# All score masks of common batches on VectorE, norm statistics and one sum of GAT 2 on GpSimd, and new orders on every engine, in a 16-batch graph network kernel

## The chip, the cores and the metric

The kernel runs on one core of a Trainium2 chip. A core has five engines that run side by side and meet through semaphores: TensorE (PE, matrix products into PSUM; its weight loads are shown apart as PEld), VectorE (DVE), ScalarE (ACT), GpSimd (POOL) and SyncE (SP, which here issues the transfers). Each engine works through its own list of instructions in order; an instruction that waits holds up all that stand behind it on its engine. The metric is the device time of one execution in microseconds (us), the median of several runs.

## The reference, cut to what matters

```python
x = _layernorm(x + _L0_gnn_ref(x, adj, ...))     # x: (16, 512, 128)
x = _layernorm(x + _L1_gnn_ref(x, adj, ...))
# _L0_gnn_ref, per batch of 512 nodes
out = relu(x @ mlp1_w + mlp1_b); residual = out              # 128 -> 256
out = elu(_gat(relu(out), None, W_fc, a_fc)) + residual      # GAT 1, no mask
out = relu(out @ mlp2_w + mlp2_b); residual = out            # 256 -> 128
out = relu(elu(_gat(relu(out), adj, W_hand, a_hand)) + residual)   # GAT 2, masked
# _gat: softmax over j of leaky_relu(f1_i + f2_j), times h, then elu
# _L1_gnn_ref, per batch: 8 heads of 16 channels
scores = where(adj > 0, q @ k.T / 4, -1e9); t = softmax(scores) @ v
x = _layernorm(x + t, ln1_g, ln1_b)
x = _layernorm(x + relu(x @ w1 + b1) @ w2 + b2, ln2_g, ln2_b)
```

There are 16 batches, two graph attention layers (GAT 1, GAT 2), one attention layer of 8 heads with the mask of `adj`, and four layer norms per batch, which the code numbers 0 to 3.

## The kernel before

The kernel is one program, written as one list of stage calls for each engine (`opening_rounds`, then `one_round` four times, then `closing_rounds`). The batches `at[0]` to `at[15]` overlap: in a common round batch a is in its first product, b in GAT 1, c in GAT 2, d and e in the heads' attention, f and g in the feed-forward part and the last norm. Tensors that two batches use in turn exist twice (`pair`); the side products share three PSUM banks (`SIDE`, `SIDE_AT`), the head scores have two (`sc`), and the weighted heads one (`oacc`). The order in the lists is written out by hand or by a planner; nothing reorders it later.

These are the stages that the change touches:

- `scores(b, k)`, k = 0 to 15, is one block of 128x1024 head scores on TensorE (L3200). Where `on_vector(b, k)` holds, `mask_scores(b, k)` on VectorE adds the mask `neg_heads` while it copies the block to SBUF (L2265). Where it does not, TensorE adds the mask itself with two more products against an identity (L3198). `DVE_MASKED` and `MASKED_AT` say which k those are. ScalarE then takes the exponential (L1141, `exp_scores`).
- `statistics(b, i)` on VectorE makes four `bn_stats` (L2200) and, from them, four `bn_aggr` (L2204); `inverse_deviation(b, i)` on GpSimd makes 1/sqrt(variance + eps) and the offset out of that in four small steps (L661 to L672), and ScalarE applies them (`normalise`, L1175).
- `finish_gat2(a, step)` on VectorE adds the parts of GAT 2: step 0 (L2146), step 1 a sum of two SBUF tiles (L2152), step 2 the residual (L2156).
- The opening: GpSimd clears rows of `Qs` and `Ks` (L573, L575), makes the mask `neg_T` (`column_masks`, L584) and later `neg_heads` (`head_masks`, L592). VectorE makes two attention columns of `W_hand` (`prepare_hand`, L1998 to L2016) and the row masks (`row_masks`, L2123 to L2136). Batch 0 meanwhile goes through `clamp1` (L2045), `weights1` (L2059), `normalise1` (L2068, L2070), ScalarE's `positive1` and `elu_twice1` (L1036 to L1049), GpSimd's `finish_gat1` (L613), VectorE's `residual0` (L2077) and, in GAT 2, `neighbour_max` (L2089).
- `middle_part` (L2254) on VectorE casts a part of the queries or keys to bf16.
- At the end TensorE runs `keep_busy`, products whose result nobody reads (L2986), ahead of the last batch's feed-forward part (`transpose_y1`, `feed_hidden`, `feed_out`).

Of the kernel before, what the change touches and what calls it, by code (L numbers as in the profile page):

```python
# [4617 lines left out]
```

## Time and profile before

| | |
|---|---|
| median of 3 runs | 780.64 us (780.29 to 781.15) |
| the profiled execution's own time | 780.77 us |
| its span, from the first to the last instruction | 779.0 us (1.77 us lie around it) |
| busy: PE, DVE, ACT, POOL | 94%, 85%, 84%, 59% of the span |

The busy shares are of the whole span. A matrix product's busy time includes its passage through the array, so two products that follow each other overlap in the record; how much of TensorE's stream one takes is read from the starts of neighbours.

### The profile page before, as it was taken

How to read it: one execution, taken by the hardware profiler on the slowest of the kernel's cores; microseconds unless marked ns; L12 is line 12 of the kernel's file. 1: busy time of each engine (PE TensorE's matmuls, PEld its weight loads, DVE VectorE, ACT ScalarE, POOL GpSimd, SP SyncE). 2: the span in 40 equal slices, each digit the busy share in tenths (PEclk: the TensorE clock that was granted, in tenths of full speed). 3: DMA queues.
4: the chain of work that ended last, by engine and by line, in shares of the span. 5: the costliest groups of instructions: out<-in, count | busy, mean ns of one | idle time of the engine just before them, and what ended most of it. 6: DMA issues, size and time to landing. Idle time of an engine off the chain costs nothing.

```text
span 779.0 us, 13540 instructions
## 1 busy us (share of the span) xinstructions
PE 735.5 (94%) x4285; PEld 455.7 (59%) x4321; DVE 665.3 (85%) x1567; ACT 655.5 (84%) x1147; POOL 460.5 (59%) x643
## 2 busy tenths in 40 slices
PE   7798899999999999999999999999999999999992
PEld 4566756567575756657575756666475656644331
DVE  2957699889899999999999999978988999878763
ACT  3356687989989898989989898998998899999972
POOL 8423742555747466664747476654756666676565
PEclk9999999999999999999999999999999999999995
DMA  7000303120304021030303022120301212032100
GB/s 250 25 14 14 82 1 109 43 81 4 93 2 136 15 76 48 26 85 27 96 16 109 15 64 61 33 64 15 109 1 55 69 41 56 15 82 71 41 14 27
DMA packets 36631, 42.54 MB, mean 55 GB/s; under 512 B 4160, under 2 KB 29888, under 8 KB 36288
## 3 DMA queue, kind: packets, MB, share of 16 engines
q1 hardware_dynamic: 35984, 41.11, 18.1%
q8 instruction: 40, 0.66, 0.4%
q14 instruction: 47, 0.39, 0.2%
q10 hardware_dynamic: 560, 0.40, 0.2%
HBM read 12.13 MB, written 4.19 MB: 21 GB/s over the span
## 4 chain that ended last, share of the span: by engine, by line
PE 82%; DVE 10%; issue 3%; POOL 2%; ACT 2%; POOLq 0%; ACTq 0%; DVEq 0%
PE oacc L3221 14%; PE sc L3200 13%; PE side L3077 13%; PE side L3006 9%; PE side L3132 7%; PE side L3054 6%; PE side L3095 4%; PE side L3156 3%; PE side L3044 3%; PE side L3108 2%; PE side L3255 2%; DVE probs L2265 2%; PE sc L3198 2%; PE side L3247 2%; PE side L3164 1%
## 5 line engine op out<-in xcount | busy, mean ns | idle before, releaser
L2265 DVE TENSOR_TENSOR probs<-sc,neg_heads 128x1024 f32<-128x1024 f32 x206 | 246.2, 1214 | 13.4 <-PE sc L3200 8.5
L1141 ACT ACTIVATE probs<-probs 128x1024 f32<-128x1024 f32 x206 | 213.9, 1056 | 5.4 <-DVE probs L2265 4.3
L3200 PE MATMUL sc<-Qs,Ks 99*128 99x512 bf16 x512 | 156.9, 380 | 5.0 <-issue 1.6
L3077 PE MATMUL side<-h,att 128*128 128x257 f32 x512 | 121.8, 383 | 4.3 <-ACT pos L1036 1.5
L3221 PE MATMUL oacc<-probs,v 128*32 128x512 f32 x1024 | 125.2, 599 | 0.0
L3077 PEld LDWEIGHTS side<-h,att 128*128 128x128 f32 x512 | 95.0, 190 | 29.2 <-issue 6.9
L661 POOL TENSOR_SCALAR var<-mv 128x4 f32<-128x4 f32 x64 | 15.0, 235 | 122.2 <-DVE mv L2204 120.9
L651 POOL TENSOR_TENSOR low<-low,neg_T 128x1024 f32<-128x1024 f32 x32 | 67.9, 2138 | 27.7 <-DVE low L2098 27.7
L3200 PEld LDWEIGHTS sc<-Qs,Ks 99*128 99x128 bf16 x512 | 47.2, 98 | 62.5 <-issue 21.7
L613 POOL TENSOR_TENSOR pos<-pos,neg 128x512 f32<-128x512 f32 x32 | 41.1, 1287 | 62.6 <-ACT neg L1049 62.5
L1175 ACT ACTIVATE y1n<-attn,offset,rstd 128x128 f32<-128x128 f32 x124 | 53.3, 488 | 27.4 <-POOL offset L672 27.4
L668 POOL TENSOR_TENSOR rstd<-var,minus_half 128x4 f32<-128x4 f32 x64 | 66.7, 1042 | 0.0
L3054 PE MATMUL side<-Wfc,out 128*128 128x258 f32 x256 | 65.1, 388 | 0.1
L3132 PEld LDWEIGHTS side<-h,att 128*128 128x128 f32 x512 | 61.1, 191 | 5.1 <-issue 2.5
L3132 PE MATMUL side<-h,att 128*128 128x129 f32 x512 | 62.1, 275 | 0.8 <-ACT att L1081 0.8
L3221 PEld LDWEIGHTS oacc<-probs,v 128*32 128x32 f32 x1024 | 25.7, 109 | 59.7 <-issue 53.0
L3054 PEld LDWEIGHTS side<-Wfc,out 128*128 128x128 f32 x256 | 46.6, 192 | 13.0 <-issue 2.7
L2059 DVE TENSOR_SCALAR att<-side,fac 128x512 f32<-128x512 f32 x64 | 47.6, 803 | 4.2 <-PE side L3006 4.1
L1141 ACT ACTIVATE probs<-sc 128x1024 f32<-128x1024 f32 x50 | 50.8, 1030 | 0.2
L2098 DVE SCALAR_TENSOR_TENSOR low<-side,h,low 128x512 f32<-128x512 f32 x64 | 44.1, 744 | 4.0 <-ACT low L1074 3.3
L2089 DVE CUSTOM_DVE_ANT_0 low<-side,neg_nat 128x512 f32<-128x512 f32 x64 | 40.9, 684 | 3.2 <-PE side L3006 2.9
L1036 ACT ACTIVATE pos<-side,rz 128x256 f32<-128x256 f32 x64 | 29.4, 463 | 16.2 <-DVE neg L2070 15.7
(164 smaller groups left out, 1485.4 us busy)
## 6 DMA issues: line engine op xcount, KB each, us to landing
Qs<-att SPq DMA_DIRECT2D x90, 128.0 KB, 2.4
Ks<-att SPq DMA_DIRECT2D x90, 128.0 KB, 2.4
xT<-in_x_cols_dram SPq DMA_DIRECT2D x16, 256.0 KB, 2.7
x_nat<-in_x_dram SPq DMA_DIRECT2D x16, 256.0 KB, 2.7
out_dram<-y1n SPq DMA_DIRECT2D x16, 256.0 KB, 2.0
probs<-in_adj_rows_dram SPq DMA_DIRECT2D x1, 1024.0 KB, 8.0
probs<-in_adj_cols_dram SPq DMA_DIRECT2D x1, 1024.0 KB, 10.2
Qs<-probs SPq DMA_DIRECT2D x6, 128.0 KB, 2.5
```

The costliest lines, as they stand in the source:

```text
L651: nc.gpsimd.tensor_tensor(low[p][:, 2 * h:2 * h + 2, :], low[p][:, 2 * h:2 * h + 2, :], neg_T[:, 2 * h:2 * h + 2, :], ALU.add).then_inc(S[ ...
L668: nc.gpsimd.tensor_tensor(rstd[i][p][:, :], var[i][p][:, :], minus_half[:, :], ALU.pow).then_inc(S[made][p], 1)
L1141: nc.scalar.activation(probs[:, unit % 2, s, :, :], src, ACT.Exp, scale=SCALE).then_inc(S["probs_ready"][p], 1)
L1175: last = nc.scalar.activation(dst[p][:, t, :], src[p][:, t, :], ACT.Identity, scale=rstd[i][p][:, t:t + 1], bias=offset[i][p][:, t:t + 1])
L2059: nc.vector.tensor_scalar(att[p][:, j, :], side("R_rows", a)[:, :], fac1[p][:, j, 1:2], fac1[p][:, j, 2:3], ALU.mult, ALU.max).then_inc(S[ ...
L2265: nc.vector.tensor_tensor(probs[:, unit % 2, s, :, :], sc[k % 2][:, :, :], neg_heads[:, 2 * jp:2 * jp + 2, :], ALU.add).then_inc(S["masked ...
L3006: last = nc.tensor.transpose(dst[:, t * P:(t + 1) * P], src(t), ident[:, :])
L3054: last = nc.tensor.matmul(side(f"h1_{t}", a)[:, 0:2 + H], out1[p][:, k, t * P:(t + 1) * P], Wfc[:, k, :], start=(k == 0), stop=(k == HC - 1))
L3077: last = nc.tensor.matmul(side(f"gat1_{t}", a)[:, 0:H + 1], att[p][:, j, t * P:(t + 1) * P], h1[p][:, j, 2:], start=(j == 0), stop=(j == T ...
L3132: last = nc.tensor.matmul(side(f"gat2_{i}", a)[:, k * (C + 1):(k + 1) * (C + 1)], att[p][:, j, t * P:(t + 1) * P], h2[p][:, j, 2:], start= ...
L3200: last = nc.tensor.matmul(sc[k % 2][:, i, :], Ks[p][:, g * GH + s, j * P:(j + 1) * P], Qs[p][:, g * GH + s, :], start=on_vector(b, k), sto ...
L3221: last = nc.tensor.matmul(oacc[s * STRIP:(s + 1) * STRIP, :], v[p][:, 2 * jp + i, g, s, :], probs[:, unit % 2, s, i, :], start=(jp == 0 an ...
```

## The change

The set of score blocks whose mask VectorE adds grows from 206 to 228 of 256; TensorE then makes 56 mask products and not 100. By batch, the blocks left to TensorE were 32 in batches 0 to 12 and 18 in batches 13 to 15; they are 14 and 14. For eleven batches (all but 0, 1, 13, 14 and 15, `AGGREGATED`) VectorE no longer makes the four `bn_aggr` of a norm, and GpSimd computes variance and offset from the halves that `bn_stats` leaves, in nine steps and not four. Step 1 of `finish_gat2` is on GpSimd in every batch. In the opening `prepare_hand` waits for its own two weights only and comes first, part of it moves into `row_masks`, which comes before `normalise1`; one of four clears and `neg_heads` move behind `finish_gat1` of batch 0. The lists of all engines and the assignment of PSUM banks are new.

```diff
-LN_STEPS = 4
+LN_STEPS = 9
+AGGREGATED = (0, 1, 13, 14, 15)
...
-DVE_MASKED = (0, 1, 2, 3, 4, 5, 6, 8, 9, 10, 11, 12, 13, 14)
+DVE_MASKED = (0, 1, 2, 3, 4, 5, 6, 7, 8, 9, 10, 11, 12, 13, 14, 15)
...
-            for dst, src in weights:
+            for dst, src in weights[:2]:
+                sp.dma_start(dst, src).then_inc(hand_loaded, 16)
+            for dst, src in weights[2:]:
                 sp.dma_start(dst, src).then_inc(w_loaded, 16)
...
             for p in range(2):
-                pool.wait_ge(const_set, 12 + 2 * p)
+                pool.wait_ge(const_set, 12 + p)
                 nc.gpsimd.memset(Qs[p][KP:KS, :, :], 0.0).then_inc(const_set, 1)
-                pool.wait_ge(const_set, 13 + 2 * p)
-                nc.gpsimd.memset(Ks[p][KP:KS, :, :], 1.0).then_inc(const_set, 1)
-            pool.wait_ge(const_set, 16)
+            pool.wait_ge(const_set, 14)
+            nc.gpsimd.memset(Ks[0][KP:KS, :, :], 1.0).then_inc(const_set, 1)
+            pool.wait_ge(const_set, 15)
...
+                if opening(a) and h == 1:
+                    pool.wait_ge(S["gat1_ready"][p], count("gat1_ready", a, 2))
+                    nc.gpsimd.memset(Ks[1][KP:KS, :, :], 1.0).then_inc(const_set, 1)
+                    pool.wait_ge(const_set, 16)
...
+                halves, m2 = stat[i][p], gap[i][p]
+                pool.wait_ge(S[step][p], count(step, b, T))
+                pool.sem_inc(waits_passed, 1)
+                nc.gpsimd.tensor_tensor(m2[:, :], halves[:, :, 1], halves[:, :, 4], ALU.subtract
+                                        ).then_inc(S[made][p], 1)
+                nc.gpsimd.tensor_tensor(mv[i][p][:, :, :], halves[:, :, 1:3], halves[:, :, 4:6], ALU.add
+                                        ).then_inc(S[made][p], 1)
...
+            def finish_gat2(a, step):
+                p = a[1]
+                pool.wait_ge(S["w2_ready"][p], count("w2_ready", a))
+                pool.wait_ge(S["sum2_ready"][p], count("sum2_ready", a))
+                nc.gpsimd.tensor_tensor(pos2[p], pos2[p], neg2[p], ALU.add).then_inc(S["sum2b_ready"][p], 1)
...
-                dve.wait_ge(w_loaded, W_ALL)
-                dve.wait_ge(const_set, 2)
+                dve.wait_ge(hand_loaded, W_FIRST)
                 attention_columns(Wh[:, :], a_hand_b, C)
...
-                dve.wait_ge(S[step][p], count(step, b, 2 * T, T))
-                dve.sem_inc(waits_passed, 1)
-                for t in range(T):
-                    nc.vector.bn_aggr(mv[i][p][:, t, :], stat[i][p][:, t, :]).then_inc(S[step][p], 1)
+                if aggregated(b):
+                    dve.wait_ge(S[step][p], count(step, b, T))
+                    dve.sem_inc(waits_passed, 1)
+                    for t in range(T):
+                        nc.vector.bn_aggr(mv[i][p][:, t, :], stat[i][p][:, t, :]).then_inc(whole[i][p], 1)
...
                 transpose_heads(at[15], 1)
-                keep_busy(22, neg_T[:, 0, :])
-                released("attn_ready", at[14], 2, 1)
+                keep_busy(26, neg_T[:, 0, :])
+                released("attn_ready", at[15], 2, 1)
                 transpose_y1(at[15])
-                released("attn_ready", at[15], 2, 2)
+                keep_busy(3, neg_T[:, 0, :])
+                released("y1T_copied", at[15], 1, 1)
                 feed_hidden(at[15])
-                released("attn_ready", at[15], 2, 1)
+                keep_busy(3, neg_T[:, 0, :])
+                released("hid_ready", at[15], 1, 1)
                 feed_out(at[15])
```

Three places in the order of instructions follow; line numbers in the rows of the change are its own.

**VectorE in the opening.** The rows begin with `weights1` of batch 0 before, and with `clamp1` of batch 0 in the change; `Wh`, `rows_b` and `ident` rows are `prepare_hand`, `neg_nat` to the second `neg_nat` are `row_masks`, `rz1` and `neg1` are `normalise1`. Before:

```order
L2059 TENSOR_SCALAR att_0<-side1,fac1_0 128x512 x4
L1998 ISA probs,Wh<-Wh,probs 128x128
L1998 ISA Wh 128x1
L1998 ISA probs,Wh<-Wh,probs 128x128
L1998 ISA Wh 128x1
L2013 TENSOR_TENSOR rows_b<-rows_b 128x128
L2014 TENSOR_REDUCE probs<-ident 128x8
L2016 COPY probs<-probs 128x128
L2068 RECIPROCAL rz1_0<-side0 128x1
L2070 TENSOR_SCALAR neg1_0<-side0,rz1_0 128x256
```

In the change:

```order
L2105 TENSOR_SCALAR fac1_0<-fac1_0 128x4
L2119 TENSOR_SCALAR att_0<-side2,fac1_0 128x512 x4
L2183 TENSOR_REDUCE probs<-ident 128x8
L2185 COPY probs<-probs 128x128
L2189 TENSOR_SCALAR neg_nat<-probs 128x2048
L2192 TENSOR_REDUCE row_count<-neg_nat 128x4
L2194 TENSOR_SCALAR empty<-row_count 128x4
L2197 TENSOR_SCALAR occupied<-empty 128x4
L2200 TENSOR_SCALAR neg_empty<-empty 128x4
L2202 TENSOR_SCALAR neg_nat<-neg_nat,occupied 128x512 x4
L2128 RECIPROCAL rz1_0<-side1 128x1
L2130 TENSOR_SCALAR neg1_0<-side1,rz1_0 128x256
```

The columns of `W_hand` have moved ahead of `clamp1`, and the whole of `row_masks` now stands between `weights1` and `normalise1`.

**GpSimd in the opening.** The rows run from the clears of `Qs` and `Ks` to the first row of batch 0's terms of GAT 2 (`s2_0`). Before:

```order
L573 MEMSET Qs_0 3x4096
L575 MEMSET Ks_0 3x4096
L573 MEMSET Qs_1 3x4096
L575 MEMSET Ks_1 3x4096
L584 TENSOR_SCALAR neg_T<-probs 128x2048
L613 TENSOR_TENSOR pos1_0<-pos1_0,neg1_0 128x512 x2
L623 TENSOR_TENSOR s2_0<-h2_0,fmax2_0 128x4
```

In the change:

```order
L590 MEMSET Qs_0 3x4096
L590 MEMSET Qs_1 3x4096
L592 MEMSET Ks_0 3x4096
L601 TENSOR_SCALAR neg_T<-probs 128x2048
L630 TENSOR_TENSOR pos1_0<-pos1_0,neg1_0 128x512 x2
L635 MEMSET Ks_1 3x4096
L609 TENSOR_TENSOR neg_heads<-neg_T,occupied_b 128x2048
L644 TENSOR_TENSOR s2_0<-h2_0,fmax2_0 128x4
```

The last clear and `neg_heads` have moved between batch 0's `finish_gat1` and its terms of GAT 2.

**TensorE in the first common round.** The rows are those around the last block of scores of the older of two batches in the heads' attention (`Qs_1`). Before:

```order
L3221 MATMUL oacc<-probs,v_1 32x512 x8
L3198 MATMUL sc1<-neg_heads,ident_bf 128x512
L3200 MATMUL sc1<-Qs_1,Ks_1 128x512
L3198 MATMUL sc1<-neg_heads,ident_bf 128x512
L3200 MATMUL sc1<-Qs_1,Ks_1 128x512
L3006 MATMUL side2<-ident,fac1_0 128x128 x4
L3054 MATMUL side0<-Wfc,out1_1 128x258 x2
```

In the change (L3266 is the score product, L3198 there is GAT 2's weighted sum):

```order
L3266 MATMUL sc0<-Qs_1,Ks_1 128x512 x2
L3198 MATMUL side1<-h2_1,att_1 128x129 x8
L3266 MATMUL sc1<-Qs_1,Ks_1 128x512 x2
L3198 MATMUL side2<-h2_1,att_1 128x129 x8
L3287 MATMUL oacc<-probs,v_1 32x512 x8
L3143 MATMUL side1<-h1_0,att_0 128x257 x4
```

The two mask products of this block are gone, and other side products stand around it.

## Rows read from the trace of the kernel before

**Rows 1.** The page: span, and busy time of each engine.

```profile
span 779.0 us, 13540 instructions
PE 735.5 (94%) x4285; PEld 455.7 (59%) x4321; DVE 665.3 (85%) x1567; ACT 655.5 (84%) x1147; POOL 460.5 (59%) x643
```

**Rows 2.** By stretch: length; PE, PEld, DVE, ACT, POOL busy (instructions); granted clock; DMA.

```profile
329.12:372.79 43.67, 43.45 (x262) 27.83 (x263) 41.36 (x97) 40.63 (x73) 27.26 (x40) 1.00 0.19 56
...
700.00:720.00 20.00, 19.39 (x118) 8.38 (x112) 16.21 (x42) 19.69 (x34) 12.96 (x19) 1.00 0.23 65
760.00:780.00 20.00, 3.90 (x14) 2.50 (x14) 7.26 (x36) 3.99 (x8) 10.18 (x17) 0.57 0.07 26
```

**Rows 3.** Instructions in order of time, TensorE in a common round.

```profile
385.45 0.38 PE L3198 MATMUL sc<-neg_heads,ident_bf 128*128 128x512 bf16 x1
385.67 0.38 PE L3200 MATMUL sc<-Qs,Ks 99*128 99x512 bf16 x1
...
387.20 1.05 PE L3255 MATMUL side<-M,y1T 128*128 128x128 f32 x8
```

**Rows 4.** Groups by line and form in that round (329.12 to 372.79), VectorE.

```profile
L2265 DVE TENSOR_TENSOR probs<-sc,neg_heads 128x1024 f32<-128x1024 f32 x14 | 16.7, 1213 | 0.3 <-PE sc L3200 0.2
L2254 DVE CAST att<-low 128x512 bf16<-128x512 f32 x3 | 3.0, 989 | 0.1
L2204 DVE BATCH_NORM_AGGREGATE mv<-stat 128x2 f32<-128x6 f32 x16 | 1.5, 158 | 0.6
L2152 DVE TENSOR_TENSOR pos<-pos,neg 128x512 f32<-128x512 f32 x1 | 0.7, 681 | 0.0
```

**Rows 5.** The same for GpSimd and ScalarE.

```profile
L661 POOL TENSOR_SCALAR var<-mv 128x4 f32<-128x4 f32 x4 | 0.9, 235 | 7.0 <-DVE mv L2204 7.0
...
L672 POOL TENSOR_TENSOR offset<-offset,rstd 128x4 f32<-128x4 f32 x4 | 0.8, 201 | 0.3
...
L1175 ACT ACTIVATE y1n<-attn,offset,rstd 128x128 f32<-128x128 f32 x8 | 3.4, 485 | 2.1 <-POOL offset L672 2.1
```

**Rows 6.** Instructions in order of time, VectorE in the opening.

```profile
15.17 3.03 DVE L2045 TENSOR_SCALAR fac<-fac 128x4 f32<-128x4 f32 x1 [0.75 <-ACT fac L1028]
...
27.39 0.17 DVE L2068 RECIPROCAL rz<-side 128x1 f32<-128x1 f32 x1
...
31.29 2.19 DVE L2123 TENSOR_SCALAR neg_nat<-probs 128x2048 bf16<-128x2048 int32 x1
...
35.84 0.99 DVE L2128 TENSOR_SCALAR empty<-row_count 128x4 f32<-128x4 f32 x1
...
38.31 0.16 DVE L2025 TENSOR_REDUCE local<-h 128x1 f32<-128x4 f32 x1
...
40.28 0.69 DVE L2077 SCALAR_TENSOR_TENSOR out<-side,out 128x512 f32<-128x512 f32 x1 [0.70 <-PE side L3006]
40.89 0.16 DVE L2045 TENSOR_SCALAR fac<-fac 128x4 f32<-128x4 f32 x1
...
46.85 0.69 DVE L2089 CUSTOM_DVE_ANT_0 low<-side,neg_nat 128x512 f32<-128x512 f32 x1 [0.28 <-PE side L3006]
...
80.81 2.82 DVE L2254 CAST probs<-low 128x512 bf16<-128x512 f32 x2
```

**Rows 7.** The same, GpSimd in the opening.

```profile
14.67 3.51 POOL L575 MEMSET Ks<- 3x4096 bf16 x1
20.16 7.12 POOL L584 TENSOR_SCALAR neg_T<-probs 128x2048 bf16<-128x2048 int32 x1 [1.99 <-DMA probs<-in_adj_cols_dram]
31.13 1.26 POOL L613 TENSOR_TENSOR pos<-pos,neg 128x512 f32<-128x512 f32 x1 [3.85 <-ACT neg L1049]
35.54 1.26 POOL L613 TENSOR_TENSOR pos<-pos,neg 128x512 f32<-128x512 f32 x1 [3.14 <-ACT neg L1049]
...
78.94 4.06 POOL L592 TENSOR_TENSOR neg_heads<-neg_T,occupied_b 128x2048 bf16<-128x2048 bf16 x1
```

**Rows 8.** The same, TensorE at the end.

```profile
763.92 2.05 PE L3255 MATMUL side<-M,y1T 128*128 128x128 f32 x8 [0.87 <-ACT y1T L1191]
```

More of the change, by code:

```diff
@@ L208, in gnn_kernel @@
         rstd = [pair(f"rstd{i}", [P, T]) for i in range(4)]
-        offset = [pair(f"offset{i}", [P, T]) if i in ACT_NORMS else None for i in range(4)]
+        gap = [pair(f"gap{i}", [P, T]) for i in range(4)]
+        offset = [pair(f"offset{i}", [P, T]) for i in range(4)]
         first_parts = (probs[:, 1, 0:2, :, :].rearrange("p a b n -> p (a b) n")[:, 0:3, :].bitcast(BF16)
@@ L249, in gnn_kernel @@
         last_weighted = sem("last_weighted")
+        whole = [[sem(f"whole{i}_{p}") for p in range(2)] for i in range(4)]
         waits_passed = sem("waits_passed")
@@ L338, in opening, with aggregated, aggregated_so_far @@
             return b[0] == 0 and b[1] == 0
+        def aggregated(b):
+            return 2 * b[0] + b[1] in AGGREGATED
+        def aggregated_so_far(b):
+            return sum(n % 2 == b[1] and n <= 2 * b[0] + b[1] for n in AGGREGATED)
         def last(b):
@@ new lines, in inverse_deviation @@
+                nc.gpsimd.tensor_tensor(var[i][p][:, :], m2[:, :], m2[:, :], ALU.mult).then_inc(S[made][p], 1)
+                pool.wait_ge(S[made][p], count(made, b, LN_STEPS, 3))
+                nc.gpsimd.tensor_scalar(var[i][p][:, :], var[i][p][:, :], C / 4.0, C * EPS, ALU.mult, ALU.add
+                                        ).then_inc(S[made][p], 1)
+                nc.gpsimd.tensor_scalar(offset[i][p][:, :], mv[i][p][:, :, 0], -0.5 * C ** 0.5, None, ALU.mult
+                                        ).then_inc(S[made][p], 1)
@@ L2870, in closing_rounds @@
-                neighbour_max(at[14], 1)
+                row_maxima(at[13])
+                arguments2(at[14], 0)
                 mask_scores(at[12], 12)
-                mask_scores(at[12], 13)
-                row_maxima(at[13])
+                clamp1(at[15])
+                arguments2(at[14], 1)
+                arguments2(at[14], 2)
+                arguments2(at[14], 3)
                 weights1(at[15], 0)
@@ L3582, in opening_rounds @@
+                released("arg2_ready", at[3], 4, 4)
+                feed_out(at[0])
+                scores(at[1], 12)
+                scores(at[1], 13)
+                attend_heads(at[1], 1, 1)
+                released("h1_copied", at[5], 4, 2)
+                attend1(at[4], 0, 0)
+                released("y2_ready", at[0], 1, 1)
+                attend2(at[3], 0, 0)
+                attend2(at[3], 0, 1)
+                released("att1_ready", at[4], 4, 4)
                 project_v(at[2])
-                scores(at[1], 13)
@@ L3760, in opening_rounds @@
+                released("attn_ready", at[2], 2, 2)
                 project2(at[5], 0)
@@ new lines, in opening_rounds @@
+                released("out1_ready", at[7], 2, 2)
+                feed_out(at[2])
+                row_scores(at[4], ((at[3], 11), (at[3], 12),))
+                scores(at[3], 13)
+                released("h1_copied", at[7], 4, 1)
+                rows_of_factors1(at[6])
+                scores(at[3], 14)
+                released("hid_ready", at[2], 1, 1)
+                attend2(at[5], 0, 0)
+                attend2(at[5], 0, 1)
+                scores(at[3], 15)
+                released("y2_ready", at[2], 1, 1)
@@ L3885, in one_round @@
                 feed_hidden(f)
-                for read, value in last_reader(c, ("out1_ready", a, 2, 1)):
+                for read, value in last_reader(a, ("arg2_ready", c, 4, 4)):
                     pe.wait_ge(read, value)
-                rows_of_terms2(c, 0)
+                project1(a, 0)
+                scores(e, 12)
+                for read, value in last_reader(f, ("out1_ready", a, 2, 2)):
+                    pe.wait_ge(read, value)
+                feed_out(f)
+                row_scores(d, ((e, 11), (e, 12)))
@@ L3974, in one_round @@
                 hidden2(b, 0)
[L3975 to L3976 removed]
+                for read, value in last_reader(d, ("res1_ready", b, 2, 2)):
+                    pe.wait_ge(read, value)
+                project_v(d)
+                hidden2(b, 1)
+                for read, value in last_reader(c, ("attn_ready", e, 2, 2)):
+                    pe.wait_ge(read, value)
+                transpose_x1(c)
+                scores(d, 6)
@@ new lines, in one_round @@
+                scores(d, 7)
+                for read, value in last_reader(b, ("out2_ready", b, 1, 1)):
+                    pe.wait_ge(read, value)
+                project2(b, 0)
+                for read, value in last_reader(b, ("x1T_copied", c, 1, 1)):
+                    pe.wait_ge(read, value)
+                project2(b, 1)
+                for read, value in last_reader(a, ("v_copied", d, 1, 1)):
+                    pe.wait_ge(read, value)
+                project1(a, 3)
+                for read, value in last_reader(b, ("h2_copied", b, 2, 1)):
+                    pe.wait_ge(read, value)
@@ L3984, in closing_rounds @@
+                scores(d, 8)
+                for read, value in last_reader(a, ("fmax2_ready", b, 4, 4)):
+                    pe.wait_ge(read, value)
+                rows_of_f1(a)
             def closing_rounds():
+                released("rest_ready", at[9], 2, 2)
+                hidden1(at[12], 0)
                 scores(at[8], 9)
+                released("rest_ready", at[9], 2, 1)
+                hidden1(at[12], 1)
                 scores(at[8], 10)
-                released("out2_ready", at[10], 1, 1)
@@ new lines, in closing_rounds @@
+                scores(at[10], 5)
+                attend1(at[12], 3, 1)
+                released("pos1_ready", at[12], 4, 2)
+                transpose_heads(at[9], 0)
+                released("pos1_ready", at[12], 4, 3)
+                transpose_heads(at[9], 1)
+                scores(at[10], 6)
+                attend_heads(at[10], 0, 0)
+                attend_heads(at[10], 0, 1)
+                released("attn_ready", at[9], 2, 1)
+                feed_out(at[8])
+                released("pos1_ready", at[12], 4, 4)
```

3253 lines of the change are left out of this document (1607 added, 1646 removed), and 96 rows, old and new, of tables (MASKED_AT, SIDE, SIDE_AT).

## The prediction

> **What bounds the kernel now.** I read the page first. TensorE is busy for 94% of the span, VectorE for 85%, ScalarE for 84% and GpSimd for 59% [rows 1]. Such shares mix stages, so I turned to the busy time by stretch, taking one common round, from one block's start to the same block's start a round later [rows 2]. There TensorE has 43.45 of 43.67 us, VectorE 41.36, ScalarE 40.63 and GpSimd 27.26. The reader is to see that three engines are nearly full at once: TensorE's stream sets the round, VectorE has 2.31 us in which it isn't busy, ScalarE 3.04. A saving on TensorE counts only as far as the other two can follow.
>
> It differs at the ends. From 700 to 720 us ScalarE is busy for 19.69 of 20 us and VectorE for 16.21; there ScalarE sets the pace. In the last stretch all engines are mostly idle and the granted clock is 0.57 of full, that is, partly at the lower of TensorE's two levels (1.2 and 2.4 GHz) [rows 2]: one chain through the last batch. In the opening the instructions in order of time [rows 6, 7] show long steps that are no work: they end with an instruction of another engine.
>
> **The mask products.** In the order of time a mask product starts at 385.45 us and the next product at 385.67 [rows 3], so one takes 0.22 us of TensorE's stream (0.218 over many such pairs is what I use). 44 go. Of these 36 belong to batches 0 to 12, where TensorE sets the pace: 36 x 0.218 = 7.85 us. The 8 of batches 13 to 15 lie where ScalarE does, and I count them as nothing; the bound is another 1.7 us. In a common round two blocks, four products, go: 43.67 - 0.87 = 42.80.
>
> **What VectorE pays for that.** Fourteen masks take 16.7 us in a round, 1.19 each; two more are +2.39. Sixteen `bn_aggr` take 1.5 us off, the sum of GAT 2 0.7 [rows 4]: 41.36 + 2.39 - 1.5 - 0.7 = 41.55. Of its 2.31 us not busy 0.6 stood before the `bn_aggr` and goes with them [rows 4]. If the other 1.71 stay, VectorE needs 43.26; if they were waits for TensorE, only 41.55. The target 42.80 lies between these, nearer to 43.26; I take it, since at 42.80 VectorE would be no fuller (97%) than TensorE is now (99%).
>
> **What GpSimd pays.** Per common round it gets the sum, 1.26 us (its row for the like of GAT 1 [rows 7]), and five more small steps in each of four norms. Such steps take 0.20 and 0.24 us [rows 5]; 4 x 5 x 0.22 = 4.4. So 27.26 + 1.26 + 4.4 = 32.9 of 42.8 us, 77%. It doesn't become the bound. But a norm's result comes later: 1.1 us more on GpSimd, less (1.5 + 0.6)/4 = 0.5 on VectorE, +0.6. ScalarE already waits 2.1 us in the round for such a result [rows 5]. I count nothing for it, as ScalarE at 40.6 us has the room; the bound above stands with the rivals.
>
> VectorE's casts take 0.99 us each in the round [rows 4], and one pair in the opening takes 2.82 us, until just after GpSimd's `neg_heads` ends at 78.94 + 4.06 = 83.0 [rows 6, 7]. So such a cast waits while GpSimd works, and a fuller GpSimd makes it wait more: at most 3 x 0.99 x (77/62 - 1) = +0.7 per round. The Trainium skill (Perfetto Trace Analysis, Optimizing Scalar/DVE Operations) goes further: the two share a read port, so that moving work between them "might not help"; by that rule the 0.7 is due in full. I take 0, since the two-input sum that leaves VectorE needs the same memory.
>
> **The opening.** Batch 0 leads. `clamp1` starts at 15.17 and ends at 18.20 us, when GpSimd's fourth clear ends (14.67 + 3.51 = 18.18) [rows 6, 7]. With three clears ahead of it, it runs at once, 3.0 us earlier. The columns of `W_hand` leave this path too, for a place ahead of `clamp1`; I count that as nothing, since the row masks, which take their place, wait for a landing anyway (next). But `row_masks` now comes before `normalise1`. It can't start before the adjacency has landed; GpSimd's `neg_T` shows that landing, 20.16 us [rows 7]. Its step `empty` took 0.99 us and ended at 36.83 with a GpSimd sum (35.54 + 1.26 = 36.80), so it waits for a running GpSimd instruction, as `clamp1` did. In the change it comes 35.84 - 31.29 = 4.55 us after the start, at about 24.7, and must wait for `neg_T`'s end at 27.28. What follows `empty` takes 38.31 - 36.83 = 1.48 us, so `normalise1` starts at 28.8 where it started at 27.39 [rows 6]: 1.4 us later.
>
> After it, the 7 us of row masks (31.29 to 38.31) are gone. GpSimd's second sum of batch 0 ended at 36.80 [rows 7]; it moves to 38.2 by the late start, and back to 36.0 if ScalarE's copies of batch 1, which now stand ahead, gave their 2.2 us. With 1.2 us for the transposes the second half of `residual0` starts at 37.2 to 39.4 and not at 40.28 [rows 6]: 0.9 to 3.1 us earlier. On the other side GpSimd now clears for 3.5 us and makes `neg_heads` for 4.06 right behind that sum, and `clamp1` of batch 1 came 4.1 us behind the sum (40.89 against 36.80) [rows 6, 7], where the clear ends and `neg_heads` starts. If it comes just too late it waits for 4.1 us, and TensorE's next product of batch 0 stands behind it in the list: the gain turns into a loss of 1.0. So up to `neighbour_max` (46.85 before [rows 6]) it is -3.1 to +1.0; I take -1.2, about the middle, since nothing says on which side the clamp falls.
>
> Then `neg_heads` is gone from 78.94, which held the casts until 83.0: -2.0 of the 2.2 us (a cast's own time stays). The sum of GAT 2 lies on the chains of batches 0 and 1: 1.26 on GpSimd for 0.68 on VectorE, +0.6 each, +1.2. The opening: -1.2 - 2.0 + 1.2 = -2.0.
>
> **The end.** `feed_out` of the last batch takes 2.05 us for eight products [rows 8], the same eight 1.05 in a common round [rows 3]: it runs at the lower clock after a pause of TensorE. Three idle products now stand before each of the last two stages, inside ScalarE's copies. -1.0; between 0 and -1.2.
>
> **The sum.** -7.85 - 2.0 - 1.0 = -10.85. The profiled execution has a span of 779.0 and 1.77 us around it (780.77, 0.13 above the median): 768.15 + 1.77 = **769.9 us**. Its own range is 766 to 773.5.
>
> **Rivals.**
> - *VectorE becomes the bound.* For: 43.26 us if its gaps stay. Against: part of them are waits for TensorE. Then a round gives 0.41 and not 0.87 us, 3.7 and not 7.85 in all: 774.1; with the casts' 0.7 on top, up to 781. I take 775.
> - *The row masks stand behind `neg_T`.* `neg_nat` (31.29, 2.19 us) ran while a GpSimd sum ran until 32.39 [rows 6, 7]; it either wasn't held or was held for 1.1 us and ran in the other 1.1. Both it and `neg_T` are released by the same landing. If `neg_T` comes first, `normalise1` starts 4.7 us later than I said: 27.28 + 4.55 + 0.16 + 1.48 = 33.5. With the clamp's loss the opening's first part is +5.7 and not -1.2: 776.8. The Trainium skill (SBUF — State Buffer, Who interferes with whom) has it so: a `tensor_scalar` from SBUF to SBUF can take both ports and then blocks for a whole GpSimd instruction. The row allows it and doesn't prove it.
> - *Slower: ScalarE stands in the norms.* The place is `normalise` in ScalarE's list, ahead of the exponentials. If the 0.6 us by which a norm is later is felt in two of four norms, ScalarE needs 40.65 + 3.04 + 1.2 = 44.9 us per round, 1.2 over the old one; for the eleven batches with the new steps +13.2 in place of -7.85. Span 779.0 + 13.2 - 3.0 = 789.2, time 791. It decides as soon as ScalarE's time not busy stays above 3.0 us. Against it: the 2.1 us of waits cost TensorE nothing now.
> - *Better.* The clamp comes in time (-3.1 for -1.2), and the 1.7 us of the last batches count: 766.3; with a shorter wait or two in the new ends 765.
>
> **How the numbers follow.** Chances: forecast 0.48, VectorE 0.20, row masks 0.10, slower 0.10, better 0.12. The range 764 to 778 leaves out the slower case, the upper end of the VectorE case and a tail below. A measurement of this kernel tells some 0.2% (1.6 us) from no change. Of the VectorE and row-mask cases together a small part ends at 779 to 782, or beyond: faster 0.84, same 0.05, slower 0.11.
>
> **What would show it.** Right: a common round of 42.8 us, 16 masks in it, VectorE's `bn_aggr` only in five batches; the first `clamp1` at 0.2 us; `empty` ending with `neg_T` near 27.3; `neighbour_max` between 43.7 and 47.9; the last eight products in 1.1 us. Wrong: a round near 43.3 with VectorE without gaps; `neg_nat` ending at 28 or later; ScalarE waiting for `offset` by more than 3 us a round. New waits in the closing rounds, which I have not costed edit by edit, would show as TensorE idle between 600 and 750 us.

## The result, and the profile after

The changed kernel takes 785.50 us (median of 4 runs, 784.12 to 786.15); the kernel before, measured beside it, 780.46 (778.85 to 781.15). The ratio is 1.0070, with an interval of 1.0036 to 1.0104: it is slower by about 5 us, where 769.9 was forecast, and lies outside the range of 764 to 778. The profiled execution took 784.12 us with a span of 782.3. In the experiments below, single runs of the kernel before spread from 774.9 to 784.0 us, so the ratios and their intervals count there, and the round, which a profiled execution repeats, more than either. The page of the changed kernel:

```profile
span 782.3 us, 13534 instructions
PE 735.6 (94%) x4271; PEld 450.2 (58%) x4287; DVE 664.6 (85%) x1397; ACT 653.5 (84%) x1147; POOL 525.3 (67%) x879
```

Beside [rows 1] GpSimd is busy for 65 us more; the other engines have changed by at most 5.5. Busy time by stretch (columns as in [rows 2]), for a common round and one stretch of the opening:

```profile
341.50:385.07 43.57, 43.39 (x260) 27.41 (x260) 41.25 (x82) 40.54 (x73) 32.58 (x60) 1.00 0.17 50
20.00:40.00 20.00, 11.04 (x45) 9.06 (x43) 12.11 (x19) 5.12 (x10) 11.92 (x4) 0.77 0.02 8
```

The round takes 43.57 us and not 42.80, although the mask products are gone: of 0.87 us only 0.10 arrived. VectorE's 41.25 is close to the 41.55 that the forecast summed, GpSimd's 32.58 to its 32.9. What TensorE waits for is read from the chain that ended last (start, length, what):

```profile
378.98 0.89 PE side L3072 x8
...
379.89 2.42 ACT low L1139 x4
...
382.38 0.51 ACT fac L1093 x2
...
382.91 1.19 DVE fac L2105
384.10 0.17 issue
384.27 0.75 DVE low L2158
385.02 0.04 issue
385.07 1.14 PE side L3120 x4
```

Before, this chain stayed on TensorE for the whole round. Now it leaves it once in each round: ScalarE's four `low_branch2` of GAT 2 (L1139) and its factors of GAT 1 (L1093), then `clamp1` (L2105), then the last `arguments2` (L2158), and only then can TensorE's projection (L3120) write the bank that `arguments2` reads. The instructions there in order of time:

```profile
382.20 2.13 POOL L672 TENSOR_TENSOR low<-low,neg_T 128x1024 f32<-128x1024 f32 x1 [0.21 <-DVE low L2158]
...
382.91 1.45 DVE L2105 TENSOR_SCALAR fac<-fac 128x4 f32<-128x4 f32 x1
...
384.27 0.74 DVE L2158 SCALAR_TENSOR_TENSOR low<-side,h,low 128x512 f32<-128x512 f32 x1
...
385.06 0.52 PEld L3120 LDWEIGHTS side<-Wfc,out 128*128 128x128 f32 x3 [1.01 <-DVE low L2158]
385.07 0.70 PE L3120 MATMUL side<-Wfc,out 128*128 128x258 f32 x2 [0.18 <-DVE low L2158]
```

TensorE's weight loads stand 1.01 us for `arguments2`. Its products show only 0.18 us, since the two ahead of them are recorded with 1.02 us where they take 0.86 of the stream.

`clamp1` is a minimum over four elements per partition. Unhindered it takes 0.16 us (it did in every common round before); here it takes 1.45 and ends at 384.36, when GpSimd's `mask_arguments2` (L672, called `mask_attention` in the expectations below), a sum from 382.20, has ended at 384.33. The new order has put it between the third and the fourth `arguments2`, while before it stood ahead of all four; and the second `arguments2` is what releases that GpSimd sum. So the two meet in every common round. The clamps of six other batches behind the opening are held too and take 0.53 to 1.66 us.

In the opening, VectorE:

```profile
19.38 1.23 DVE L2189 TENSOR_SCALAR neg_nat<-probs 128x2048 bf16<-128x2048 int32 x1 [0.28 <-DMA probs<-in_adj_cols_dram]
...
22.96 4.63 DVE L2194 TENSOR_SCALAR empty<-row_count 128x4 f32<-128x4 f32 x1
...
29.08 0.17 DVE L2128 RECIPROCAL rz<-side 128x1 f32<-128x1 f32 x1
...
40.24 0.69 DVE L2137 SCALAR_TENSOR_TENSOR out<-side,out 128x512 f32<-128x512 f32 x1 [0.16 <-PE side L3072]
...
42.19 3.65 DVE L2105 TENSOR_SCALAR fac<-fac 128x4 f32<-128x4 f32 x1 [0.75 <-ACT fac L1093]
...
49.30 0.69 DVE L2149 CUSTOM_DVE_ANT_0 low<-side,neg_nat 128x512 f32<-128x512 f32 x1 [0.40 <-issue]
```

and GpSimd, `neg_T` and `neg_heads`:

```profile
19.45 8.13 POOL L601 TENSOR_SCALAR neg_T<-probs 128x2048 bf16<-128x2048 int32 x1 [4.84 <-DMA probs<-in_adj_cols_dram]
...
41.76 4.05 POOL L609 TENSOR_TENSOR neg_heads<-neg_T,occupied_b 128x2048 bf16<-128x2048 bf16 x1
```

`empty` ends at 27.59 with `neg_T` (27.58), as forecast; the `clamp1` of batch 1 came 0.43 us after `neg_heads` had begun and ended with it at 45.8. `neighbour_max` of batch 0 starts at 49.30 (46.85 before [rows 6]).

### The profile page after: what moved, and what is told of

Same layout as the page of the kernel before. It is cut to its first block, busy times and chain, and to the rows that moved or that the text cites. A ratio compares the mean times of both kernels' runs of the same rounds, so it can differ in the third digit from the quotient of the medians.

```text
span 782.3 us, 13534 instructions
## 1 busy us (share of the span) xinstructions
PE 735.6 (94%) x4271; PEld 450.2 (58%) x4287; DVE 664.6 (85%) x1397; ACT 653.5 (84%) x1147; POOL 525.3 (67%) x879
## 4 chain that ended last, share of the span: by engine, by line
PE 72%; DVE 12%; ACT 8%; issue 3%; DMA 2%; POOL 2%; SPq 0%; POOLq 0%; ACTq 0%; DVEq 0%
PE side L3143 14%; PE oacc L3287 11%; PE sc L3266 11%; PE side L3072 9%; PE side L3198 6%; PE side L3120 5%; PE side L3161 3%; PE side L3222 3%; ACT low L1139 3%; DVE probs L2328 2%; PE side L3110 2%; DVE low L2158 2%; ACT probs L1206 2%; PE side L3174 2%; DVE fac L2105 2%
## 5 line engine op out<-in xcount | busy, mean ns | idle before, releaser
L2328 DVE TENSOR_TENSOR probs<-sc,neg_heads 128x1024 f32<-128x1024 f32 x228 | 271.6, 1214 | 19.8 <-PE sc L3266 17.2
L1206 ACT ACTIVATE probs<-probs 128x1024 f32<-128x1024 f32 x228 | 234.5, 1056 | 5.9 <-DVE probs L2328 5.8
L3266 PE MATMUL sc<-Qs,Ks 99*128 99x512 bf16 x512 | 153.9, 380 | 5.3 <-DVE probs L2328 3.5
L3143 PE MATMUL side<-h,att 128*128 128x257 f32 x512 | 123.9, 387 | 8.6 <-ACT pos L1101 6.2
L3266 PEld LDWEIGHTS sc<-Qs,Ks 99*128 99x128 bf16 x512 | 45.7, 98 | 72.4 <-issue 32.0
L672 POOL TENSOR_TENSOR low<-low,neg_T 128x1024 f32<-128x1024 f32 x32 | 68.0, 2135 | 23.3 <-DVE low L2158 23.3
L3120 PE MATMUL side<-Wfc,out 128*128 128x258 f32 x256 | 67.2, 389 | 2.1 <-DVE low L2158 1.5
L630 POOL TENSOR_TENSOR pos<-pos,neg 128x512 f32<-128x512 f32 x32 | 40.7, 1280 | 36.6 <-ACT neg L1114 36.4
L3198 PEld LDWEIGHTS side<-h,att 128*128 128x128 f32 x512 | 60.7, 191 | 6.3 <-issue 3.1
L3198 PE MATMUL side<-h,att 128*128 128x129 f32 x512 | 62.4, 276 | 0.1
L3120 PEld LDWEIGHTS side<-Wfc,out 128*128 128x128 f32 x256 | 46.2, 191 | 24.7 <-DVE low L2158 7.0
L725 POOL TENSOR_TENSOR pos<-pos,neg 128x512 f32<-128x512 f32 x16 | 20.4, 1275 | 58.9 <-ACT neg L1166 47.0
L712 POOL TENSOR_TENSOR var<-var,minus_half 128x4 f32<-128x4 f32 x44 | 47.8, 1086 | 3.4
L2158 DVE SCALAR_TENSOR_TENSOR low<-side,h,low 128x512 f32<-128x512 f32 x64 | 44.7, 743 | 3.6 <-ACT low L1139 3.3
L1139 ACT ACTIVATE low<-side,f2s 128x512 f32<-128x512 f32 x64 | 39.3, 689 | 4.5 <-PE side L3072 4.4
```

The lines of the kernel that those rows point to most:

```text
L672: nc.gpsimd.tensor_tensor(low[p][:, 2 * h:2 * h + 2, :], low[p][:, 2 * h:2 * h + 2, :], neg_T[:, 2 * h:2 * h + 2, :], ALU.add).then_inc(S[ ...
L1139: nc.scalar.activation(low[p][:, j, :], side("R2_rows", a)[:, :], ACT.Identity, bias=f2s[p][:, j:j + 1]).then_inc(S["low2_ready"][p], 1)
L1206: nc.scalar.activation(probs[:, unit % 2, s, :, :], src, ACT.Exp, scale=SCALE).then_inc(S["probs_ready"][p], 1)
L2158: nc.vector.scalar_tensor_tensor(low[p][:, j, :], side("R1_rows", a)[:, :], h2[p][:, j, 1:2], low[p][:, j, :], ALU.add, ALU.max).then_inc( ...
L2328: nc.vector.tensor_tensor(probs[:, unit % 2, s, :, :], sc[k % 2][:, :, :], neg_heads[:, 2 * jp:2 * jp + 2, :], ALU.add).then_inc(S["masked ...
L3120: last = nc.tensor.matmul(side(f"h1_{t}", a)[:, 0:2 + H], out1[p][:, k, t * P:(t + 1) * P], Wfc[:, k, :], start=(k == 0), stop=(k == HC - 1))
```

## The experiments

Each kernel was timed against the kernel before on the same chip.

**Is it the held clamp, or is VectorE full?** Three kernels change the clamp alone, one takes other work off GpSimd and gives it to VectorE.

`clamp_behind`, in the common round:

```diff
-                clamp1(b)
                 arguments2(c, 3)
+                clamp1(b)
```

> The changed kernel with one swap in the four common rounds alone: clamp1(b) stands one place later on VectorE, behind the last arguments2(c, 3). Theory (clamp1, which takes 0.16 us when nothing holds it, is held for 1.3 us in each common round by GpSimd's mask_attention, and the last arguments2, for whose bank TensorE waits, stands behind it): arguments2 starts 1.3 us earlier, a common round falls from 43.57 to 42.7 to 43.0 us, the time by 2.0 to 3.5 us. Rival (VectorE is full: 41.25 us busy and the rest short waits of its own): the round stays at 43.4 to 43.57, the time within 0.7 us of the changed kernel.

Measured: 782.57 us, ratio 1.0021 (0.9994 to 1.0047); round 42.92. `arguments2` no longer waits, TensorE gets 0.65 us a round back, and the time falls as expected; the span falls by 2.6 us, four times 0.65. The clamp itself is still held (1.00 us), but nobody waits for it there:

```profile
382.11 1.00 DVE L2105 TENSOR_SCALAR fac<-fac 128x4 f32<-128x4 f32 x1
...
383.48 1.03 PE L3120 MATMUL side<-Wfc,out 128*128 128x258 f32 x4
```

The opening has the same order as in the changed kernel and went otherwise in this execution: `neg_T` began at 19.34, ahead of VectorE's `neg_nat`, which was then held to its end.

```profile
19.41 8.12 DVE L2189 TENSOR_SCALAR neg_nat<-probs 128x2048 bf16<-128x2048 int32 x1
```

That is the rival *The row masks stand behind `neg_T`*. `normalise1` began at 31.54 us and not at 29.08. The clamp of batch 1 then came at the end of the clear (44.14), ahead of `neg_heads` (44.22), and took 0.24 us; `neighbour_max` of batch 0 began at 49.36, as late as in the changed kernel (49.30). Which of the two instructions starts first after the landing isn't fixed by the lists.

`clamp_columns`, in every batch (the waits on `clamp1_ready` count four per batch):

```diff
-                nc.vector.tensor_scalar(fac1[p][:, :, 0], fac1[p][:, :, 0], FACTOR_LIMIT, None, ALU.min
-                                        ).then_inc(S["clamp1_ready"][p], 1)
+                for t in range(T):
+                    nc.vector.tensor_scalar(fac1[p][:, t, 0:1], fac1[p][:, t, 0:1], FACTOR_LIMIT, None, ALU.min
+                                            ).then_inc(S["clamp1_ready"][p], 1)
```

> The changed kernel with clamp1 as four instructions of one column each (128x1) and not one of four columns, in all batches, at the same places; columns of one element per partition ran beside GpSimd unheld in this trace (shift, 0.14 us under the clear of Ks). Theory (the held clamp is what eats the gain): each clamp1 takes under 0.5 us, the common round 42.7 to 43.0, neighbour_max of batch 0 at 46 to 47 us and not 49.3, the time down by 5 to 9 us, to 776 to 780. Rival (VectorE full): round above 43.4, time down by at most 3 us, all of it in the opening. If the single columns are held as well, nothing changes and the form says nothing.

Measured: 775.78 us, ratio 0.9934 (0.9908 to 0.9960), span 773.0. In order of time:

```profile
333.82 4.23 POOL L672 TENSOR_TENSOR low<-low,neg_T 128x1024 f32<-128x1024 f32 x2 [0.21 <-DVE low L2159]
...
334.53 0.34 DVE L2106 TENSOR_SCALAR fac<-fac 128x1 f32<-128x1 f32 x4
...
334.78 0.74 DVE L2159 SCALAR_TENSOR_TENSOR low<-side,h,low 128x512 f32<-128x512 f32 x1
```

and the round by stretch:

```profile
293.56:336.34 42.78, 42.78 (x261) 27.56 (x259) 40.40 (x85) 40.54 (x73) 32.56 (x61) 1.00 0.21 60
```

The four single columns run beside the same GpSimd sum unheld, 0.34 us together. The round is 42.78 us where the forecast had 42.80, and TensorE is busy in all of it. `neighbour_max` of batch 0 starts at 46.60. Only the form of the clamp differs, and 9.3 us of span went: 2.7 ahead of the first scores (93.95 us, 96.63 in the changed kernel), 3.2 in the four written rounds, and 3.4 in the other batches, where clamps had been held too. The 2.7 aren't the form's alone: in this execution the clamp of batch 1 came at 41.89, just ahead of `neg_heads` (42.05). In `columns_bn_aggr` below it came 0.42 us behind the start of `neg_heads`, ran beside it in 0.33 us, and `neighbour_max` began at 46.03.

`clamp_two_inputs`:

```diff
-                nc.vector.tensor_scalar(fac1[p][:, :, 0], fac1[p][:, :, 0], FACTOR_LIMIT, None, ALU.min
-                                        ).then_inc(S["clamp1_ready"][p], 1)
+                nc.vector.scalar_tensor_tensor(fac1[p][:, :, 0], fac1[p][:, :, 0], FACTOR_LIMIT, fac1[p][:, :, 0],
+                                               ALU.min, ALU.min).then_inc(S["clamp1_ready"][p], 1)
```

> The changed kernel with clamp1 as one scalar_tensor_tensor, min of the factor, the limit and the factor again, in all batches: the same value from two inputs. Theory: if only the one-input form needs what GpSimd holds, as with clamp_columns: round 42.7 to 43.0 and 5 to 9 us less; if two inputs are slowed by GpSimd (the two-input sum of x_nat took up to 1.6 us for 0.68 beside GpSimd), the clamp takes up to 1.2 us in some batches and the gain is 1 to 4 us. Rival (VectorE full): at most 3 us.

Measured: 782.74 us, ratio 1.0034 (1.0010 to 1.0057). In order of time, in the opening and in a round:

```profile
11.11 3.51 POOL L592 MEMSET Ks<- 3x4096 bf16 x1
14.15 0.17 DVE L2105 SCALAR_TENSOR_TENSOR fac<-fac 128x4 f32<-128x4 f32 x1 [0.75 <-ACT fac L1093]
...
336.77 2.13 POOL L672 TENSOR_TENSOR low<-low,neg_T 128x1024 f32<-128x1024 f32 x1 [0.20 <-DVE low L2158]
337.49 1.43 DVE L2105 SCALAR_TENSOR_TENSOR fac<-fac 128x4 f32<-128x4 f32 x1
```

With two inputs the clamp runs through GpSimd's clear (11.11 to 14.62) but is held by its sum to the end, so the round stays at 43.59. In the opening the clamp of batch 1 ran at 42.08, just ahead of `neg_heads` (42.35), and nothing held it. The first scores come 1.9 us earlier than in the changed kernel and the span is 1.8 us shorter (782.3 to 780.5): that is the opening's part, as the 2.6 us of span of `clamp_behind` are that of the four rounds.

`bn_aggr_back`:

```diff
-AGGREGATED = (0, 1, 13, 14, 15)
+AGGREGATED = tuple(range(16))
```

> The changed kernel with bn_aggr on VectorE and the four-step form on GpSimd in all 16 batches (the lists stay). Theory (the held clamp sets the round; GpSimd's mask_attention still starts behind arguments2(c, 1), so the clamp is held as before): round 43.4 to 43.8, time within 2 us of the changed kernel. Rival 1 (VectorE full): 1.5 to 2.1 us more per round, time up by 8 to 15 us. Rival 2 (the fuller GpSimd is what costs): round below 43.2, time down by 3 us or more.

Measured: 789.13 us, ratio 1.0104 (1.0066 to 1.0141); round 44.66. My theory's 43.4 to 43.8 was too low, and rival 1's prices (1.5 to 2.1 us per round, 8 to 15 in all) were too high: 1.09 us more per round and 3.6 us in time, where the intervals of the two kernels overlap. With the clamp held, VectorE's work does count in the round. Rival 2, that the fuller GpSimd is itself the cost, falls: GpSimd had less to do and the round grew.

**What bounds the freed kernel?** The next kernels start from `clamp_columns`. `columns_bn_aggr` has the edit of `bn_aggr_back`. `columns_sum_back` puts step 1 of `finish_gat2` back on VectorE in every batch (in the lists, `finish_gat2(c, 1)` goes from GpSimd to VectorE, ahead of `finish_gat2(c, 2)`). In `columns_masks` VectorE skips the blocks that its table no longer names, two in each of the six batches that have no table of their own, and TensorE masks them:

```diff
-DVE_MASKED = (0, 1, 2, 3, 4, 5, 6, 7, 8, 9, 10, 11, 12, 13, 14, 15)
+DVE_MASKED = (0, 1, 2, 3, 4, 5, 6, 8, 9, 10, 11, 12, 13, 14)
```

> clamp_columns with bn_aggr on VectorE in all 16 batches. Theory (with the clamp free, TensorE sets the round at 42.78; VectorE, busy for 40.40, gets 1.5 us and 0.6 of waits and stays under it): round 42.8 to 43.1, time within 2 us of clamp_columns. Rival (VectorE sets the round also with a free clamp): round 43.8 or more, time up by 4 us or more.

> clamp_columns with step 1 of finish_gat2 on VectorE, right ahead of step 2, in all batches; GpSimd loses 1.27 us and VectorE gets 0.68 per batch. Theory (in the freed kernel TensorE at 42.78 and VectorE, 40.40 us busy and about 1.8 to 2.4 us of short waits, are both nearly full): round 42.9 to 43.4, time up by 0 to 4 us. Rival (the sum on GpSimd lies on a chain and costs 0.6 us): time down by 1 us or more.

> clamp_columns with blocks 7 and 15 of batches 1 and 4 to 8 masked on TensorE again: 24 products more there, 12 masks of 1.2 us fewer on VectorE. Theory (TensorE sets the round once the clamp is free): round 43.65 with both batches in it, time up by 24 x 0.218 = 5.2 us, or 4 to 5.5. Rival (VectorE sets it): round below 42.8, time the same or less.

Measured: `columns_bn_aggr` 780.53 us, ratio 1.0009 (0.9986 to 1.0033), round:

```profile
337.65:381.35 43.70, 43.47 (x260) 27.47 (x259) 41.71 (x101) 40.56 (x73) 28.73 (x41) 1.00 0.18 52
```

`columns_sum_back` 779.91 us, ratio 1.0008 (0.9983 to 1.0033), round:

```profile
335.39:378.56 43.17, 42.93 (x260) 27.57 (x259) 40.91 (x86) 40.57 (x73) 30.89 (x60) 1.00 0.19 54
```

`columns_masks` 785.90 us, ratio 1.0056 (1.0040 to 1.0072), 10 us over `clamp_columns` where 5.2 were expected, round:

```profile
341.35:385.55 44.20, 43.70 (x263) 28.00 (x264) 38.25 (x83) 41.06 (x73) 32.64 (x61) 1.00 0.17 50
```

In the first two VectorE is busy for 41.71 of 43.70 and 40.91 of 43.17 us, as it is for 40.40 of 42.78 in `clamp_columns`: 2.0 to 2.4 us are left over each time, and the round grows with its work: by 0.92 us for 1.31 and by 0.39 for 0.51. This speaks for the rival that I had called *VectorE becomes the bound*; my theory for `columns_bn_aggr` failed. In nine of the eleven kernels whose round is given in this document, the one before among them, the round is VectorE's busy time and 1.9 to 2.4 us. That is a count and not a mechanism: the chain that ended last is on VectorE for only a part of the round, from 339.2 to 354.5 us in `columns_bn_aggr` (then on ScalarE until 362.3) and from 346.9 to 353.3 in `columns_sum_back` (then on GpSimd until 359.0).

TensorE binds too: with two masks less, VectorE has 6 us to spare and the round is 1.42 us longer, more than the 0.87 of the four products. Of the other 0.55, 0.39 is one wait: a block that TensorE masks stays in its PSUM bank until ScalarE's exponential has read it, and TensorE's next scores stand for that at 357.15. In the freed kernel both engines are nearly full, and all three parts of the change in the round earn their place.

**Does the hold cost in the kernel before too?** `before_columns` is the kernel before with the clamp of `clamp_columns`; `before_clamp_late` has the clamp where the change put it:

```diff
-                clamp1(b)
...
                 arguments2(c, 2)
+                clamp1(b)
                 arguments2(c, 3)
```

> The kernel before with clamp1 as four instructions of one column, nothing else. Its clamps were 0.16 us in the common rounds (not held) and held once for 2.9 us, in the opening behind GpSimd's clear. Theory (the form gives nothing by itself, only where GpSimd holds the clamp): common round 43.67, neighbour_max of batch 0 within 3 us earlier, time down by 0 to 3 us. Rival (the form is simply faster): round below 43.4, time down by 5 us or more.

> The kernel before with clamp1(b) of the four common rounds moved from ahead of arguments2(c, 0) to between arguments2(c, 2) and arguments2(c, 3), its place in the changed kernel. Both theories expect the clamp at 1.2 to 1.5 us there, held by GpSimd's mask_attention. If the hold costs wherever it stands: round 44.5 to 45, time up by 3 to 5 us. If it costs only as VectorE has no slack left in the changed kernel (before: 2.31 us not busy at 14 masks): round within 0.3 of 43.67, time within 1.5 us of the kernel before.

Measured: `before_columns` 779.44 us, ratio 0.9989 (0.9960 to 1.0017), round 43.82: in the rounds the form gives nothing by itself. In the opening of the profiled execution (775.98 us) `normalise1` began at 19.96, ahead of `neg_T` (20.46), where it had come at 27.39 behind `neg_T` [rows 6, 7], and `neighbour_max` of batch 0 at 42.02 (46.85 before), 4.8 us earlier and not within 3. `before_clamp_late` 794.55 us, ratio 1.0168 (1.0137 to 1.0198). Its chain:

```profile
344.28 1.77 DVE low L2098 x3
346.05 0.22 issue
346.26 1.67 DVE fac L2045
347.94 0.14 issue
348.07 0.62 PE side L3006 x4
```

The round is 46.07 us there, 47.4 and 47.0 on either side, 2.4 to 3.7 more than before; neither theory went that far. The clamp is held for 1.5 us, and TensorE, which in that order needs it early, stands 1.9 us for it; the mean granted clock is 0.96 to 0.99 in these rounds, where it was 1.00 [rows 2]. VectorE's slack hid none of it. The place and the hold cost together here, and this run doesn't part them.

**The ends.** `no_idle_products` is `clamp_columns` without the two `keep_busy` of three products. `rows_behind` is `clamp_columns` with `row_masks` moved:

```diff
-                row_masks(at[0])
                 normalise1(at[0], 0)
                 normalise1(at[0], 1)
                 normalise1(at[0], 2)
                 normalise1(at[0], 3)
+                row_masks(at[0])
```

`masks_split` is `rows_behind` with the masks from `empty` on behind `clamp1(at[1])`, and TensorE's and ScalarE's steps for them (`spread_occupied`, `keep_occupied`) behind `rows_of_factors1(at[1])` and `relu_out2(at[0])`.

> clamp_columns without the two keep_busy of three products ahead of the last feed_hidden and feed_out. Theory (they keep the granted clock up): the last eight products take 2.0 us and not 1.13, time up by 0.8 to 1.2 us. Rival (the 26 products before hold the clock up alone): no change.

> clamp_columns with row_masks behind the four normalise1 of batch 0 and not ahead of them. Theory (row_masks, with its step empty held until neg_T ends at 27.9 us, keeps normalise1 back, TensorE stands from 24 to 30.6 us for a bank that normalise1 and ScalarE have to read, and the clock falls to half): normalise1 starts near 21 us and not at 29.4, the second half of batch 0's residual0 ends at 33 to 36 us and not at 40.6, neighbour_max of batch 0 starts 5 to 8 us earlier, the time falls by 4 to 8 us against clamp_columns, to 768 to 772. Rival (the gap of the opening is given back later, since neg_heads and the queries of batch 0 wait for GpSimd): neighbour_max earlier, the first scores at 92 to 94 us, the time within 1.5 us of clamp_columns.

> rows_behind with row_masks cut in two: up to row_count behind normalise1, from empty on behind clamp1 of batch 1; spread_occupied on TensorE behind the factors of batch 1, keep_occupied on ScalarE behind relu_out2 of batch 0. In rows_behind residual0 of batch 0 waited until 37.5 us for transposes that stood behind occupied, while GpSimd's second sum had ended at 30.4. Theory: residual0 at 31.5 to 33, neighbour_max of batch 0 at 39 to 41 and not 43.98, the time 3 to 5 us below rows_behind, 767 to 770. Rival (neg_heads is then late and the scores or the terms of GAT 2 wait for it): neighbour_max earlier, time within 1 us of rows_behind.

Measured: `no_idle_products` 776.82 us (0.9939, 0.9924 to 0.9954), span 774.0, both 1.0 us over `clamp_columns`. The intervals of the times overlap; in the trace the last eight products take 1.84 us and not 1.13, which agrees with what was forecast for the idle products. `rows_behind` 772.38 us, ratio 0.9884 (0.9869 to 0.9899), 3.4 us under `clamp_columns`: `neighbour_max` starts at 43.98, 2.6 us earlier and not 5 to 8. The step that kept it was a new one, on TensorE:

```profile
35.52 1.11 PE L3073 MATMUL oacc<-ident,occupied 128*128 128x128 f32 x4 [8.96 <-DVE neg_nat L2203]
```

These transposes wait for the masks, and the ones for `residual0` stand behind them. The masks themselves were late since `empty` was held once more, now by GpSimd's clear (2.36 us, to 34.01). `masks_split` takes them out of the way: 768.36 us, ratio **0.9841** (0.9814 to 0.9868), VectorE:

```profile
31.61 1.28 DVE L2138 SCALAR_TENSOR_TENSOR out<-side,out 128x512 f32<-128x512 f32 x2
...
34.40 0.16 DVE L2197 TENSOR_SCALAR empty<-row_count 128x4 f32<-128x4 f32 x1
...
39.22 0.69 DVE L2150 CUSTOM_DVE_ANT_0 low<-side,neg_nat 128x512 f32<-128x512 f32 x1 [0.53 <-PE side L3076]
```

`empty`, now where GpSimd is idle, takes 0.16 us and not 4.63 (2.36 in `rows_behind`). As expected, and the fastest version, some 12 us below the kernel before.

## Why the prediction was wrong

**The step that failed** is the one on what VectorE pays for a fuller GpSimd: "I take 0". Its upper bound, +0.7 us per round, was worked out from the casts alone, and from where they stood before. The casts in fact came free: 0.42 us each in the round after, 0.99 before [rows 4], since they no longer meet a long GpSimd sum. (There are two in a round; the third in those rows is one that the window cut.) What the new order moved under such a sum was the clamp, +1.29 us on VectorE in each common round, at a place where TensorE waits behind it. The casts' line in the round after, and ScalarE's norms (further down):

```profile
L1240 ACT ACTIVATE y1n<-attn,offset,rstd 128x128 f32<-128x128 f32 x8 | 3.4, 481 | 0.0
...
L2317 DVE CAST att<-low 128x512 bf16<-128x512 f32 x2 | 0.8, 416 | 0.0
```

For the opening I had read the order in just this way, and had the clamp of batch 1 as a condition; for the round I took the counts of instructions and not their neighbours. The rows of before held the price: a clamp held for 3.0 us [rows 6].

A second step failed beside it: "The target 42.80 lies between these, nearer to 43.26; I take it". With 41.55 us of work on VectorE that left it 1.25 us not busy. The round after has 2.32, and no round in this document has less than 1.9. So the forecast's own sum for VectorE would hardly have fitted into 42.80 with a free clamp either: `columns_bn_aggr`, with 41.71, took 43.70. That `clamp_columns` reaches 42.78 is in part luck, since the casts gave back 1.1 us on VectorE that I had not counted.

**Point by point.** The mask products: right, at 0.87 us per round, as soon as nothing hides them (42.78 us measured, 42.80 forecast). The work sums of VectorE (41.25 for 41.55) and GpSimd (32.58 for 32.9): right in total, VectorE's only because casts and clamp traded places. VectorE as a rival: 775 us and 0.20 was too mild. It said that VectorE's gaps stay, and they did: the changed kernel's round is its 41.25 us, with the hold in them, and 2.32. `columns_bn_aggr` and `columns_sum_back` show that more work on it costs even with a free clamp. The row masks behind `neg_T`: not in this execution (`neg_nat` ended at 20.61), but so in that of `clamp_behind`. ScalarE in the norms: it didn't happen; ScalarE's wait for `offset`, 2.1 us in a round before, is 0.0 in the round after. My slower case had the sign and not the mechanism.

The opening: the first `clamp1` at 0.17 us, `empty` ending with `neg_T`, `normalise1` at 29.08 (28.8 forecast) were right. Two sizes were off. `residual0` came at 40.24 and not at 37.2 to 39.4, since TensorE had stood for 6 us and went on at the lower of its two levels, 1.2 GHz: the granted clock is 0.51 from 30.3 to 34.2 us and 0.77 in the mean from 20 to 40, where it was 0.93 in the kernel before:

```profile
30.33 3.79 PE L3143 MATMUL side<-h,att 128*128 128x257 f32 x8 [6.19 <-ACT pos L1101]
```

And the clamp came just after `neg_heads` began. I had "-1.2, about the middle" with +1.0 as the bound; it was +2.45. The 2.0 us of `neg_heads` at the first casts did come back: 2.1 between batch 0's first norm on ScalarE (75.28 us, before 72.78) and its first scores (96.63, before 96.24). The net was +0.4 for the -2.0 forecast, and -2.3 in `clamp_columns`. As `clamp_behind` shows, another execution can lose the same time in another place.

The end: right, as far as `no_idle_products` can tell. The last eight products take 1.13 us where they took 2.05 [rows 8]:

```profile
768.04 1.13 PE L3321 MATMUL side<-M,y1T 128*128 128x128 f32 x8 [0.22 <-ACT y1T L1256]
```

**What is left.** From the first scores to the end the forecast was -7.85 - 1.0 = -8.85 us. `clamp_columns` has (773.0 - 94.0) - (779.0 - 96.2) = -3.8. Four written rounds give 4 x 0.89 = 3.6 and the end 1.0, so the other batches gave nothing (+0.8), where some 4.4 were forecast. Part of it is the same hold on a cast, in `clamp_columns`:

```profile
200.94 2.13 POOL L672 TENSOR_TENSOR low<-low,neg_T 128x1024 f32<-128x1024 f32 x1 [2.02 <-DVE low L2159]
...
201.43 1.92 DVE L2318 CAST att<-low 128x512 bf16<-128x512 f32 x1
```

TensorE stands 0.81 us behind it. Another part may be that VectorE with its masks is now nearly full from 700 to 720 us in that kernel (19.06 of 20 us in `masks_split`, 19.14 here, 16.21 before [rows 2]). How much each takes was not tested, and the rest of these waits stays open.

**The mechanism.** The traces show an exclusive hold: the later of two instructions waits for the end of the earlier, here 1.45, 3.65 and 4.63 us for 0.16. The Trainium skill (SBUF — State Buffer, Who interferes with whom) says that VectorE and GpSimd share one pair of ports, that whichever has the pair holds it for the whole of an instruction, and that a VectorE instruction with two SBUF inputs meets only GpSimd instructions that read; the two-input clamp agrees with it, 0.17 us beside the clear and 1.43 beside the sum. By that rule the place of every such instruction beside a GpSimd one has to be read, which is what the forecast left out. Why four single columns escape the hold no run here shows.
